# Quantizing a linear block's weights inside an attention: magnitudes in halves, passes spread over the pairs

## The diff under test

The magnitudes of a matrix are summed in two halves, one in each of steps 0 to 5, and TensorE adds both. The weight sums move from steps 1, 3, 5 to 2, 4, 6. VectorE does one pass in each of steps 3 to 8 for the first two matrices; the third matrix gets two passes behind the last step, and its last pass behind the copy of the quantized activations. The two products of the fill go ahead of the pairs, one behind the transposes of the activations and one behind the first query product. Waits for the quantized weights are split by matrix.

```diff
@@ -57,9 +57,8 @@
 WARM_EXPERTS_HIDDEN = 6
 WARM_FIRST_PAIRS = 4
 WARM_FFN_NORM = 14
-MAGNITUDES_AT = (0, 2, 4)
-SUMS_AT = (1, 3, 5)
-QUANT_AT = ((2, 3, 3), (4, 5, 6), (7, 8, 8))
+SUMS_AT = (2, 4, 6)
+QUANT_AT = ((3, 4, 5), (6, 7, 8))
 SPLIT_AT = 4
 WHOLE = ((0, 0), (1, 2))
 SPLIT = [(f, g) for f in range(2) for g in range(NG) if (f, g) not in WHOLE]
@@ -150,8 +149,8 @@
         top8 = sb("top8", [P, 8])
         cand = sb("cand", [P, 2, 8])
         score = sb("score", [P, EX])
-        wstat = sb("wstat", [P, 9])
-        wabs, wscale, winv = (wstat[:, 3 * n:3 * n + 3] for n in range(3))
+        wstat = sb("wstat", [P, 12])
+        wabs, wscale, winv = wstat[:, 0:6], wstat[:, 6:9], wstat[:, 9:12]


         ringGU = sb("ringGU", [P, RING, GU])
@@ -331,7 +330,7 @@
             def gate_up_group(f, g):
                 last = last_in_slot(f, g)
                 if f == 1 and g < 3:
-                    sp.wait_ge(sem("wq_ready"), 3)
+                    sp.wait_ge(sem("wq_ready"), WQ_ORDER.index(g) + 1)
                 elif f == 1 and g == 3:
                     sp.wait_ge(sem("q_gu"), 4)
                 elif last >= 0:
@@ -573,6 +572,8 @@
                     fuse(1, FUSE_QUERIES)
                 keep_clock(WARM_ATTENTION_NORM[l])
                 ln_transposes(stage)
+                if l == 0:
+                    fuse(0, FUSE_FILL[:1])
                 pe.wait_ge(sem("xt_done"), TRANSPOSED.index(stage) + 1)
                 base = l * PAIRS

@@ -662,15 +663,13 @@
                     mm(PB[6][:, 0:D], CCT[:, n % 2, :], PF[:, t, :], start=(t == 0), stop=(t == PAIRS - 1)).then_inc(sem("y_done"), 1)

                 if l == 0:
-                    pe.wait_ge(sem("fuse_copied"), FUSE_FILL[0])
                     queries(0)
+                    fuse(0, FUSE_FILL[1:])
                 for t in range(PAIRS + 5 + l):
                     if 0 <= t - 2 < PAIRS:
                         scores(t - 2)
                     if l == 0 and t < PAIRS:
                         wide(t)
-                    if l == 0 and t == 1:
-                        fuse(0, FUSE_FILL)
                     if 0 <= t - 1 < PAIRS:
                         narrow(t - 1)
                     if l == 1 and t in range(1, 4):
@@ -691,13 +690,15 @@
             def weight_sum(n):

                 m = WQ_ORDER[n]
-                pe.wait_ge(sem("w_abs"), n + 1)
+                pe.wait_ge(sem("w_abs"), 2 * (n + 1))
                 pe.wait_ge(sem("qh_copied"), min(SUMS_AT[n] // 2 + 2, NHG))
                 if n == 0:
                     pe.wait_ge(sem("ones_set"), 1)
                 else:
                     pe.wait_ge(sem("w_scaled"), n)
-                mm(PB[0][:, m:m + 1], ones[:, :], wabs[:, m:m + 1], start=True, stop=True).then_inc(sem("w_summed"), 1)
+                for half in range(2):
+                    last = mm(PB[0][:, m:m + 1], ones[:, :], wabs[:, 2 * m + half:2 * m + half + 1], start=(half == 0), stop=(half == 1))
+                last.then_inc(sem("w_summed"), 1)

             def adjacency():
                 pe.wait_ge(sem("a_kept"), 2)
@@ -717,7 +718,7 @@
                     last = tr(xqT[:, k * P:(k + 1) * P], XQ[:, k * P:(k + 1) * P], identb[:, :])
                 last.then_inc(sem("xqT_done"), 1)
                 pe.wait_ge(sem("xqT_copied"), 1)
-                pe.wait_ge(sem("wq_ready"), 3)
+                pe.wait_ge(sem("wq_ready"), 2)
                 pe.wait_ge(sem("fuse_copied"), FUSE0[1] + FUSE_NORM[-1] + 1)
                 for m in range(2):
                     for c in range(2):
@@ -734,6 +735,7 @@
                         last = tr(hT[:, c * P:(c + 1) * P], hqb[:, half * 512 + c * P:half * 512 + (c + 1) * P], identb[:, :])
                     last.then_inc(sem("q_T"), 1)
                 pe.wait_ge(sem("a_summed"), 1)
+                pe.wait_ge(sem("wq_ready"), 3)
                 for c in range(8):
                     if c % 4 == 0:
                         pe.wait_ge(sem("q_Tcopied"), c // 4 + 1)
@@ -980,6 +982,9 @@
                         for step, at in enumerate(steps):
                             if l == 0 and t == at:
                                 weights_quantized(WQ_ORDER[n], step)
+                if l == 0:
+                    for step in range(2):
+                        weights_quantized(WQ_ORDER[2], step)
                 dve.wait_ge(sem("y_done"), base + PAIRS)
                 done(v.tensor_tensor(X[:, :], X[:, :], PB[6][:, 0:D], ALU.add))

@@ -1008,6 +1013,7 @@
                 link(v.tensor_scalar(su, xs, wscale[:, 1:2], None, ALU.mult))
                 dve.wait_ge(sem("xqT_done"), 1)
                 v.tensor_copy(XQT, PB[0][:, 0:P].bitcast(BF16).rearrange("p (k s) -> p k s", k=KD)).then_inc(sem("xqT_copied"), 1)
+                weights_quantized(WQ_ORDER[2], 2)

                 dve.wait_ge(sem("g_ready"), 1)
                 v.tensor_scalar(gkeep, gsig, -0.5, 0.5, ALU.mult, ALU.add)
@@ -1185,13 +1191,12 @@
                             act.wait_ge(sem("down_done"), n - 2)
                         sc.copy(HT[:, (n - 1) % 2, :], PB[4][:, :]).then_inc(sem("ht_copied"), 1)

-            def magnitudes(some):
-                for m in some:
-                    act.wait_ge(sem(f"w1ffn_loaded{m}"), 16)
-                    sc.activation(MF[:, :, :].rearrange("p k w -> p (k w)"), rF[:, m, :], ACT.Abs, accum_out=wabs[:, m:m + 1])\
-                        .then_inc(sem("w_abs"), 1)
-                    act.wait_ge(sem("w_abs"), WQ_ORDER.index(m) + 1)
+            def magnitudes(n, half):
+                m, cols = WQ_ORDER[n], slice(half * I1, (half + 1) * I1)
+                act.wait_ge(sem(f"w1ffn_loaded{m}"), 16)
+                sc.activation(MF[:, half, :], rF[:, m, cols], ACT.Abs, accum_out=wabs[:, 2 * m + half:2 * m + half + 1]).then_inc(sem("w_abs"), 1)
+                act.wait_ge(sem("w_abs"), 2 * n + half + 1)

             def attention(l, n_T):
                 if l == 0:
@@ -1255,9 +1261,8 @@
                         probabilities(t - 3 - l)
                     if l == 0 and 0 <= t - 4 < PAIRS:
                         contexts(t - 4)
-                    if l == 0 and t in MAGNITUDES_AT:
-                        n = MAGNITUDES_AT.index(t)
-                        magnitudes(WQ_ORDER[n:n + 1])
+                    if l == 0 and t < 6:
+                        magnitudes(t // 2, t % 2)
                     if l == 0 and t == PAIRS + 1:
                         fuse(1, FUSE_DRAIN)
                     if l == 1 and t == SPLIT_AT:
```

## What the kernel has to compute

```python
x = x + L0_attention(...); x = x + L0_moe(...)
x = x + L1_latent_attention(layernorm(x), ctx, ...)      # 16 heads
def quant_weight(w):
    scale = mean(abs(w)) + 1e-5
    return clip(round(w / scale), -1, 1), scale
def qlinear(x, w):
    wq, ws = quant_weight(w); xq, xs = quant_act(x)
    return einsum('bsi,oi->bso', xq, wq) * xs * ws
gate = silu(qlinear(x, w_gate)); up = qlinear(x, w_up)
x = x + qlinear(gate * up, w_down)                       # 3 matrices, 256 x 1024 each
x = x + L2_graph(...); x = x + L2_moe(...)
x = x + L3_latent_attention(...); x = x + L3_moe(...)
```

## Baseline

| what | value |
|---|---|
| time, median of 3 | 238.2 us |
| the profiled execution: its time, its span | 239.25 us, 237.6 us |
| spans of the 8 cores | 233.6 to 237.6 us |
| PE busy | 204.7 us (86%) |
| DVE busy | 134.2 us (56%) |
| ACT busy | 108.7 us (46%) |
| granted clock, 95 to 112 us | 1.00 |
| granted clock, 112 to 125 us | 0.87 |
| granted clock, 125 to 160 us | 0.80 |
| chain that ended last | PE 58%, DVE 12%, DMA 11%, issue 7%, ACT 5% |

### Its profile

How to read it: one execution, slowest core, us unless ns; L and a number is a source line. 1 busy time by engine, 2 the same in 40 slices (tenths; PEclk the granted TensorE clock), 3 DMA queues, 4 the chain that set the end, 5 groups by cost and what they waited for, 6 DMA issues and landing times.

```text
span 237.6 us, 4474 instructions; the slowest of 8 cores (233.6 to 237.6 us)
## 1 busy us (share of the span) xinstructions
PE 204.7 (86%) x1320; PEld 148.9 (63%) x1321; DVE 134.2 (56%) x364; ACT 108.7 (46%) x244; POOL 54.2 (23%) x40
## 2 busy tenths in 40 slices
PE   0977996999996997899978876896989898899995
PEld 0544475787885886776645544564656576578884
DVE  2352798659440388888736754222587524956720
ACT  2143819564131644754355656241595505636310
POOL 1012558566000000000000001017061001927400
PEclk9999997999999999999999999687999999999999
DMA  5999999999999999983259320001305000054300
GB/s 96 294 303 315 340 309 332 307 304 323 325 327 339 329 326 321 246 225 68 90 182 316 116 97 1 3 0 19 157 4 178 3 0 1 0 190 166 90 0 22
DMA packets 8615, 41.94 MB, mean 177 GB/s; under 512 B 1104, under 2 KB 1936, under 8 KB 6416
## 3 DMA queue, kind: packets, MB, share of 16 engines
q1 hardware_dynamic: 8592, 41.66, 56.0%
HBM read 41.53 MB, written 0.13 MB: 175 GB/s over the span
## 4 chain that ended last, share of the span: by engine, by line
PE 58%; DVE 12%; DMA 11%; issue 7%; ACT 5%; SPq 3%; POOL 1%; DVEq 1%; ACTq 0%; POOLq 0%
DMA ringGU<-in_w 11%; PE banks L555 11%; PE banks L537 9%; PE banks L416 4%; PE banks L632 4%; PE banks L662 3%; PE banks L589 3%; PE banks L644 3%; PE banks L654 3%; PE banks L547 3%; PE banks L601 3%; PE banks L620 2%; PE banks L615 2%; PE banks L515 1%; PE banks L444 1%
## 5 line engine op out<-in xcount | busy, mean ns | idle before, releaser
L537 PE MATMUL banks<-WGr,XTr 128*128 128x512 f32 x144 | 37.4, 409 | 0.1
L1328 POOL TENSOR_TENSOR rstd<-vare,minus_half 128x1 f32<-128x1 f32 x9 | 4.9, 548 | 130.7 <-DVE vare L784 123.2
L537 PEld LDWEIGHTS banks<-WGr,XTr 128*128 128x128 f32 x144 | 26.9, 188 | 6.7 <-issue 0.9
L1307 POOL TENSOR_TENSOR WGr<-ringGU,WGr 128x1024 fp32r<-128x1024 f32 x12 | 28.6, 2379 | 3.1 <-ACT WGr L1113 2.7
L1113 ACT CAST WGr<-ringGU 128x1024 fp32r<-128x1024 f32 x24 | 24.4, 1048 | 10.3 <-PE banks L537 5.7
L555 PE MATMUL banks<-ringD,WORK 128*128 128x256 f32 x112 | 27.1, 389 | 0.0
L1316 POOL TENSOR_TENSOR WGr<-ringGU,WGr 128x512 fp32r<-128x512 f32 x12 | 18.4, 1536 | 24.4 <-ACT WGr L1113 24.4
L1224 ACT ACTIVATE WORK<-banks,WORK 128x256 f32<-128x256 f32 x32 | 14.9, 473 | 18.4 <-DVE WORK L950 15.2
L555 PEld LDWEIGHTS banks<-ringD,WORK 128*128 128x128 f32 x112 | 21.1, 197 | 2.5
L950 DVE TENSOR_REDUCE WORK<-banks 128x2 f32<-128x512 f32 x16 | 11.1, 691 | 13.6 <-PE banks L632 11.9
L891 DVE SCALAR_TENSOR_TENSOR WORK<-banks,score,WORK 128x176 f32<-128x176 f32 (+12 forms) x46 | 14.5, 373 | 7.3 <-PE banks L537 5.4
(11 more groups left out here) (199 smaller groups left out, 345.7 us busy)
## 6 DMA issues: line engine op xcount, KB each, us to landing
ringGU<-in_w SPq DMA_DIRECT2D x14, 1024.0 KB, 9.3
ringD<-in_w SPq DMA_DIRECT2D x14, 512.0 KB, 10.4
rawB<-in_B SPq DMA_DIRECT2D x4, 960.0 KB, 24.8
rawB<-in_B SPq DMA_DIRECT2D x4, 896.0 KB, 12.4
rawA<-in_A SPq DMA_DIRECT2D x4, 896.0 KB, 12.8
ringGU<-in_w1ffn SPq DMA_DIRECT2D x3, 1024.0 KB, 17.1
rawA<-in_Wq SPq DMA_DIRECT2D x4, 512.0 KB, 9.6
rawA<-in_Kq SPq DMA_DIRECT2D x4, 384.0 KB, 10.7
```

Source lines behind the costliest of these rows:

```text
L537: last = mm(bank[:, :], XTr[:, x, k, :], WGr[:, m % 2, y, w, k * GW:(k + 1) * GW], start=(k == 0 and x + y == 0), stop=(k == KD - 1 and x ...
L1307: g_.tensor_tensor(WGr[:, m % 2, 1, 1, :], ringGU[:, ring_slot(f, g), o:2 * o], WGr[:, m % 2, 0, 1, :].bitcast(F32), ALU.subtract)\
```

## On the chip

The kernel now needs 0.93% less time.

The changed kernel took 236.17 us against 238.81 us (medians of 13 runs each): a ratio of 0.9907, with a 95% interval of 0.9878 to 0.9936. That is 0.93%, or 2.2 us, faster. The medians are over all runs, three slow ones before and one after among them; the ratio compares fast runs alone, and its interval is 1.5 to 2.9 us.

A forecast was written before the change was run, and what follows sets the result against it. In the first latent attention TensorE nearly always has work, and waits cost time. Terms: 1.4 + 2.0 + 0.5 - 0.8 - 0.4 = 2.7 us off 238.2, giving 235.5 us, range 233.6 to 237.5.

The forecast's parts named there:

- the fill: First latent attention: two products, about 0.90 us each, move from between two pairs into waits of 0.86 and 0.82 us; 1.4 us gained.
- two waits: First latent attention, TensorE: the waits of 0.80 us for a query copy and 1.24 us before the last query product go; 2.0 us gained.
- the drain: End of the attention: one VectorE pass of 1.22 us fewer ahead of the last maximum, counted as 0.5 us gained.
- the weight sums: First sum waits about 0.8 us for the query copy ahead; halved sums and new places cost some 0.4 us more.
- The third matrix's last pass: Behind the attention: the third pass falls into 1.66 us that VectorE waits for quantized products, costing next to nothing.
- The way to slower: New wait and added pass land on the path, gains stay hidden, clock falls further: about 240.5 us; slower by over 1%, 0.08.

## Review

### Why the prediction was right, and where its steps missed

The forecast was 235.5 us, 2.7 us faster, out of terms for the fill, two waits, the drain, and the weight sums. Measured were 236.17 us, inside the range, and 2.2 us by the ratio of 0.9907. The direction and the range held. By the ratio, 0.93%, the outcome lies just short of the band that was called likelier, faster by over 1% (0.53), and in the one within 1% (0.39). That the total came close is partly luck: the gain in the drain was counted 0.9 us too small, the two waits and the weight sums together 1.6 us too well, and a pass of 0.55 us was counted at nothing.

**The main cause.** Two moves make the gain, and both were shown alone. The attention is measured here from the transposes of its activations to the first product behind its last output, on cores whose clock stays up: 54.05 us before and 51.83 us after. The products of the fill left step 1, where every pair behind them waited, for two gaps in which TensorE had only waited for ScalarE's copies: put back alone, they cost 1.57 us (53.40 us). One quantizing pass on VectorE left the place ahead of the last maximum: put back alone, it costs 1.40 us (53.23 us), and TensorE's wait ahead of the last transposes goes from 0.30 to 1.69 us. With both put back the attention takes 54.86 us: the rest of the change is a loss of 0.8 us. 1.57 + 1.40 - 0.8 is the 2.2 us of the attention.

**The fill, counted at 1.4 us: right.** The two products of 0.90 and 1.08 us fill waits of 0.86 and 0.82 us and run over a little; measured 1.57 us.

**The two waits, counted at 2.0 us: they went.** Neither the 0.80 us ahead of the third scores nor the 1.24 us ahead of the last query product is in the timeline after. But this did not make the middle of the attention faster, because of the weight sums below. Nor was it the halving that took the 0.80 us away: with each matrix's magnitudes summed in one pass again, and all else as changed, the attention takes the same 51.82 us.

**The drain, counted at 0.5 us: the mis-sized gain.** The step that failed is the discount: because VectorE carries a pass with every pair, in a step about as long as TensorE's, most of the 1.22 us was not to be won. The runs show the reverse: where VectorE sets the pace, a pass counts in full. From the fourth maximum to the seventh, VectorE's steps are 5.34, 4.38 and 4.99 us in the changed kernel and in each of the five variants of it that were run, to within 0.02 us. TensorE's seventh scores start anywhere from 12.7 to 13.5 us behind the fourth maximum there, and the seventh maximum always 14.7 us behind it. The step to the last maximum is 4.04 us, and 5.43 us with the pass put back. The third matrix's first two passes behind the last step cost nothing visible: VectorE still waits 1.50 us for the outputs after them.

**The weight sums, counted at 0.8 + 0.4 us of loss: too little.** The waits that were forecast came, 0.98 us ahead of the first sum and 0.24 us ahead of the second, 1.22 us in all against the 0.8 forecast. The sums themselves take 0.58, 0.58 and 0.50 us against 0.38, 0.28 and 0.28 us, 0.72 us more. Waits and longer sums come to 1.94 us; the third sum's 0.22 us of these lie where VectorE sets the pace. The other 1.72 us cancel most of the 2.04 us of waits that went. Also, the old first sum had lain in a wait for a query copy: the first scores gain only 0.06 us of its 0.38 us when it goes. With both moves put back, VectorE's fourth maximum starts 28.1 to 28.2 us behind the start of the attention, as before the change (28.2 us). The 0.8 us are lost behind it, on VectorE. From the fourth to the last maximum VectorE then takes 20.14 us against 19.31 before, with five passes in both but two weight scales in place of one, as the sums come later. The step from the fourth to the fifth, which now holds a scale, takes 5.34 us in place of 4.58. This is read from the two timelines; no run moved a scale alone. With the sums in another PSUM bank, and the wait for their scales moved from the query products, which had not waited for one, to the narrow products, the attention takes 50.37 us, 1.46 us less than the changed kernel, and the ratio to the kernel before is 0.9816 (0.9736 to 0.9896).

The wait comes from the bank and not from the data: the first sum needs magnitudes that were ready at 81.2 us and starts at 86.06 us, but its column lies in the bank from which ScalarE is copying queries, and the kernel lets it wait for that copy. The Trainium skill, "PSUM — Partial Sum Buffer", section "PSUM bank collisions raise a hardware error", says to guard PSUM with semaphores by bank and quadrant, not by address, since two engines must not be in one bank and quadrant at once. The price of the guard is 0.98 us in this trace; what happens without it, no run here shows.

**The third matrix's last pass, counted at next to nothing: 0.55 us.** It was to fall into 1.66 us that VectorE waited in the block behind the attention. That wait was read on a core whose clock was down. The other seven cores waited 0.75 to 0.76 us there, less than the pass of 1.22 us takes. Where the clock stays up, the block takes 13.25 us from the end of the attention to VectorE's last quantizing line, against 12.70 before. At the first product of the experts behind that block, 1.66 us are left of the 2.2 us won in the attention (75.37 against 77.03 us from its start, on the cores whose clock stayed up so far).

**What stays open.** These 1.66 us lie inside the interval of the time, 1.5 to 2.9 us, so that the time and the attention both give 2.2 us is partly chance. The attention also starts earlier, at 69.0 us in the profile after against 69.5 us before (medians of the cores), and at 68.5 to 68.7 us in the profiles of the five variants. The change leaves the instructions ahead of it alone. There is one profile of the kernel before, and whether this belongs to the kernel or to the execution, no run shows.

**The way to slower** was that the new wait and the moved pass would land on the path, the gains stay hidden, and the clock fall further. The wait did land there, and so did 0.55 us of a moved pass; the gains were not hidden. The mean granted clock of the cores is 0.964 to 0.985 in the profile before and in the one after.

### What to carry to other kernels

When a change moves several pieces, take the stage's own length on undisturbed cores, and undo one move at a time: here the 2.2 us of the attention were two gains of 1.57 and 1.40 us and a loss of 0.8 us, which the time alone could not tell apart. Then follow the stage behind it as well, where 0.55 us were lost again. Ask of every piece what it waits for where it now stands: a product of half a microsecond that shares a PSUM bank with the product ahead of it, in a kernel that guards by bank, waits for that product's copy as well. Find the engine that sets the pace of a stretch, by what its steps wait for: here a pass on VectorE behind the fourth maximum counted in full, and 0.22 us saved on TensorE there counted nothing. And read a gap that is to be filled on several cores: 1.66 us on one was 0.76 us on seven.

### What the runs showed of the hardware

The profile of the slowest core exaggerated this stage. In the kernel before, core 4 shows a granted clock of 0.76 from 119 to 126 us where core 0 shows 1.00, and its attention takes 55.48 us in place of 54.05: the last four output products, for one, take 1.98 us in place of 1.30. Both cores had waited 1.63 us ahead of their last transposes, so the wait alone does not decide it. In these profiles the lower clock came there only behind such a wait: of the 24 cores in the three profiles with a wait of 1.63 to 1.69 us there (the kernel before, and the two with the pass put back, alone or with the fill), one core in each had a stage some 1.4 us longer (55.48, 54.63 and 56.28 us) and a lower clock there (0.76 to 0.79 against 1.00). Of the 32 cores in the four profiles with 0.30 us there, none had. This is a count of few events and explains no part of the 2.2 us, which the other cores show alike. The Trainium skill, "TensorE: Matmul & The Clock Gate", section "What's actually happening", gives the engine two levels, 1.2 and 2.4 GHz; a mean of 0.76 over a stretch agrees with a part of it spent at the lower one.

ScalarE's sum of magnitudes over 1024 columns took 1.06 us and over 2048 columns 1.91 us, and reading out the accumulator took another 0.19 us each time: a half is 0.85 us shorter in one piece, and that made no difference to this attention's length.
